# A different order of scores, maxima and half value products within a group of four heads

## The edit

Only the string `ORDER` differs. The counts of `s`, `m` and `v` in it are the same, and so is everything that each stands for.

```diff
-    ORDER = ("mmvsssmvvmssmvssmvssmvssmsmvssmvssmsm"
-             "vssmsvmssmvssmsvmssvmsmssvvmsssvvmmss"
-             "mvsmssvmssmvsmssvmssmvssmvssmsmvssmvv")
+    ORDER = ("mmvssmvssmvsmssmvssmvsmssmvsmssvmssmv"
+             "smssvmssmsvmssvmssvmssmvvsssmvvmssmsm"
+             "vvmsssmvmssvmssvmssmvssmvssmsvmsmssvv")
     LATE_ORDER = "ssvssv" * (KT - LAG) + "vv" * LAG
     assert [ORDER.count(x) for x in "smv"] == [KT * HG, GP * TQ * NQ + 1, 2 * KT]
```

## The computation

```python
q, k, v = x_norm @ wq + bq, ctx @ wk + bk, ctx @ wv + bv      # split into 16 heads of 16 channels
score = einsum('bhqd,bhkd->bhqk', q, k) / sqrt(16)
align = softmax(score, axis=-1)
ctx   = einsum('bhqk,bhkd->bhqd', align, v)
x = x + ctx @ wo + bo
x = x + ffn(layernorm(x))                                     # 256 -> 1024 -> 256, relu
```

## Baseline

| | before |
|---|---|
| median of 3 runs | 757.66 us |
| the profiled execution's own time | 758.89 us |
| its span | 756.8 us |
| TensorE (PE) busy | 739.0 us, 98% |
| VectorE (DVE) busy | 591.2 us, 78% |
| ScalarE (ACT) busy | 538.0 us, 71% |
| GpSimd (POOL) busy | 83.6 us, 11% |
| value products, L1231 | 252.8 us on PE |
| scores, L1211 | 229.0 us on PE |
| maxima's scores, L1193 | 217.9 us on PE |
| maxima, L953 | 482.9 us on DVE |
| exponentials, L806 | 441.7 us on ACT |

### Profiler output for the unedited kernel

How to read it: one execution, slowest core, us unless ns; L and a number is a source line. 1 busy time by engine, 2 the same in 40 slices (tenths; PEclk the granted TensorE clock), 3 DMA queues, 4 the chain that set the end, 5 groups by cost and what they waited for, 6 DMA issues and landing times.

```text
span 756.8 us, 14867 instructions
## 1 busy us (share of the span) xinstructions
PE 739.0 (98%) x6074; PEld 397.1 (52%) x6074; DVE 591.2 (78%) x789; ACT 538.0 (71%) x1000; POOL 83.6 (11%) x111
## 2 busy tenths in 40 slices
PE   5999999999999999999999999999999998999998
PEld 4754444444444444444444444444444444779988
DVE  2758889999999999999999999999997136754341
ACT  3612278888898888988888888888889865383450
POOL 5421214100000021000002100000210000062000
PEclk9999999999999999999999999999999999999999
DMA  9888780000101010010101001010100000030011
GB/s 234 212 164 227 192 299 10 23 23 8 31 2 32 22 40 23 8 31 2 32 23 39 25 6 31 2 32 2 39 6 4 10 1 9 14 105 1 29 36 49
DMA packets 23907, 39.30 MB, mean 52 GB/s; under 512 B 4731, under 2 KB 13764, under 8 KB 23840
## 3 DMA queue, kind: packets, MB, share of 16 engines
q1 hardware_dynamic: 21022, 33.97, 17.0%
q0 software_dynamic: 1792, 4.18, 1.9%
q10 hardware_dynamic: 1026, 0.21, 0.2%
HBM read 22.27 MB, written 13.50 MB: 47 GB/s over the span
## 4 chain that ended last, share of the span: by engine, by line
PE 93%; DVE 3%; DMA 2%; ACT 1%; issue 0%; SPq 0%; DVEq 0%; ACTq 0%
PE ps L1231 29%; PE ps L1211 22%; PE ps L1193 17%; PE ps L1303 3%; PE ps L1168 2%; PE ps L1268 2%; PE ps L1422 2%; PE ps L1420 2%; PE ps L1421 2%; PE ps L1400 2%; PE ps L1401 2%; PE ps L1405 2%; PE ps L1151 2%; PE ps L1157 1%; PE ps L1127 1%; DVE part_max L953 1%
## 5 line engine op out<-in xcount | busy, mean ns | idle before, releaser
L953 DVE TENSOR_REDUCE part_max<-ps 128x2 f32<-128x804 f32 x512 | 482.9, 990 | 38.2 <-PE ps L1193 30.5
L806 ACT ACTIVATE r_p<-ps 128x512 f32<-128x512 f32 (+1 forms) x832 | 441.7, 596 | 83.7 <-PE ps L1211 66.5
L1231 PE MATMUL ps<-r_p,v_all 128*32 128x256 f32 (+2 forms) x3200 | 252.8, 399 | 0.7 <-ACT r_c L786 0.3
L1211 PE MATMUL ps<-r_kq 50*128 50x512 f32 (+1 forms) x832 | 229.0, 458 | 1.7 <-ACT r_p L806 1.6
L1193 PE MATMUL ps<-r_kq 48*128 48x402 f32 x1024 | 217.9, 397 | 0.8 <-DVE part_max L953 0.8
L1211 PEld LDWEIGHTS ps<-r_kq 50*128 50x128 f32 (+1 forms) x832 | 107.4, 180 | 118.9 <-ACT r_p L806 91.2
L1193 PEld LDWEIGHTS ps<-r_kq 48*128 48x128 f32 x1024 | 99.5, 184 | 81.8 <-issue 44.7
L1231 PEld LDWEIGHTS ps<-r_p,v_all 128*32 128x32 f32 (+1 forms) x3200 | 68.0, 108 | 102.1 <-issue 66.0
L1095 DVE TENSOR_TENSOR hid<-r_c,hid 128x512 fp32r<-128x512 f32 x32 | 24.7, 780 | 35.9 <-ACT hid L852 35.7
L865 ACT ACTIVATE r_c<-ps,b_sb 128x512 f32<-128x512 f32 x32 | 21.9, 687 | 27.2 <-PE ps L1405 24.6
L1422 PE MATMUL ps<-w_high,hid 128*128 128x256 f32 x128 | 36.0, 281 | 0.0
(11 more groups left out here) (117 smaller groups left out, 467.2 us busy)
## 6 DMA issues: line engine op xcount, KB each, us to landing
r_kq<-q_terms SPq DMA_DIRECT2D x32, 192.0 KB, 3.6
r_kq<-k_terms SPq DMA_DIRECT2D x8, 600.4 KB
q_terms<-q_part SPq DMA_DIRECT2D x8, 512.0 KB, 4.5
k_terms<-k_part SPq DMA_DIRECT2D x4, 800.5 KB, 11.0
xs<-in_x SPq DMA_DIRECT2D x4, 512.0 KB, 12.0
q_terms<-q_part SPq DMA_DIRECT2D x8, 256.0 KB, 4.6
xs<-in_x POOLq DMA_DIRECT2D x1, 2048.0 KB, 12.2
out_x<-xs SPq DMA_DIRECT2D x16, 128.0 KB, 1.7
```

What stands on the lines that cost most here:

```text
L806: act.activation(probs[0:rows, s % PR, j, :], ps[0:rows, e % NE, :], ACT.Exp, scale=SCALE).then_inc(prob_s, 1)
L953: dve.reduce_max(part_max[:, unit % 2, :, j, t, quarter], ps[:, bank:bank + 2, 0:MW], AX.X).then_inc(max_s, 1)
L1211: pe.matmul(ps[0:rows, e % NE, :], kpack[half, pair, kt * P:kt * P + rows], qbuf[half, pair, :], start=True, stop=True).then_inc(score_s, 1)
L1231: last = pe.matmul(ps[j * COL:(j + 1) * COL, V_BANK, cols], v, probs[0:rows, s % PR, j, cols], start=(kt == 0), stop=(kt == KT - 1 and par ...
```

## On the chip

The kernel needs nearly the same time, 0.37% more.

The kernel after takes 761.57 us (median of 22 runs, 759.70 to 766.13), the kernel before 759.01 us in as many runs on the same chips (755.88 to 762.68). The ratio is 1.0037, with a 95% interval of 1.0024 to 1.005: slower by about 2.8 us. The profiled execution's span is 759.5 us, where it was 756.8 us.

The account below looks back on a forecast made before the run. It took TensorE's queue to set the pace, VectorE close behind; 15 groups gaining 0.25 us each gave 757.7 - 3.7 = 754.0 us, between 748 and 760 us.

Parts of the forecast that it names:

- TensorE's queue bounds the groups: In 15 of the 16 groups, TensorE's queue sets the pace: busy 33.09 of 33.15 us, with VectorE close behind.
- the `m` ahead of the long stretches of `s` and `v`: Before "vvsss" and "ssvv" (earlier "sssvv" right after "ssvv"), the m is blocked about 0.3 us less than before.
- the sum that gave 754.0 us: Over 15 groups, 0.25 us each: 3.7 us taken from 757.7 us.
- 0.25 us of it a group would reach the end: Of about 0.3 us less blocking, 0.25 us a group shortens the kernel, 15 x 0.25 = 3.7 us.
- The way to a slower kernel: Four s in a group's first pieces starve ScalarE, then block three banks 0.3 us a group: about 762 us; slower 0.20.

## Review

### Why the prediction was wrong

In the string, `s` is the score of one head over 128 keys for ScalarE, `m` a pair of scores from which VectorE takes a maximum, and `v` half a value product; TensorE writes `s` into three PSUM banks, which ScalarE empties, and `m` into two pairs of banks, which VectorE empties.

The main cause of the measured 2.8 us: in the first 11 letters of a group, the new order issues the fourth score directly behind the third, where the old one had an `m`, a `v` and an `m` between them. There ScalarE has just started again after 1.64 us without work, its first exponential (0.6 us) holds the bank that the fourth score needs, and TensorE's queue stands. The `v` that ran in that time before now comes behind the wait, and leaves ScalarE dry for 0.36 us. After 7.15 us of the group the old order has done six `v` and the new one five, with the same scores and maxima. The old order with only these 11 letters taken from the new one took 768.09 us against 758.67 us, ratio 1.012 (1.0073 to 1.0168). The new order with the old head took 758.23 us against 758.06 us, ratio 1.0003 (0.9983 to 1.0023): with the head put back these runs show no loss any more. Behind that stands a balance: in an ordinary group the old head takes back 0.22 us of the 0.29 us lost, and the 0.07 us that stay are made up in three groups in which the new string is 0.19 us faster than the old one.

The prediction, step by step:

- That TensorE's queue bounds the groups, at 33.15 us each: right for the end of the chain, but 33.15 us came from one window that was 0.27 us longer than its group. Over 14 groups the old order took 32.95 us and the new one 33.18 us.
- That the `m` ahead of the long stretches of `s` and `v` would be blocked about 0.3 us less a group: wrong, and this is the step that failed. It laid the two strings against VectorE's 0.977 us with fixed prices for `v`, `s` and `m`. There was nothing like 0.3 us to be had at those places. In the old order the `m` ahead of `ssvv` starts 0.06 us behind the `s` before it, so it was held for no longer than that. The `m` ahead of `sssvv` starts 0.55 us behind the second of two `v`, and an `s` in that place in the new order starts 0.55 us behind too. From 150 to 600 us the old order had three waits for VectorE, 0.8 us in all, in which TensorE had nothing left to run. They came from the reciprocals in three of the groups. The waits of the maxima's weight loads for VectorE, hidden ones included, rose from 26.4 to 32.6 us. And the sum that gave 754.0 us had no term for ScalarE's three banks, where the measured loss arose.
- That 0.25 us of it a group would reach the end, 3.7 us in all: over the 14 groups nothing did. With the head put back, they took 32.97 us each on average, against 32.95 us. What the new spacing did gain was 0.19 us in each of three groups, and it cost 0.07 us in each of the others.
- The way to a slower kernel, four scores early in a group behind a stretch without any, ScalarE starved and its banks blocked, 0.3 us a group and about 762 us: this is what happened in kind (0.23 us a group on average, 0.29 us in an ordinary one). It was named and given a chance of 0.20. That its time, about 762 us, lies so near the measured 761.57 us is in part luck: it stood on 757.7 us, the median of three runs, where 22 runs gave 759.01 us, so it had put the loss at over 4 us and the loss was 2.8 us. The chance was set low, though ScalarE's 46.7 us of waiting for scores and its 1.64 us gap at each head were there in the trace of before. The same pricing of each letter by ScalarE that was done for VectorE would probably have shown it: from the third to the fourth `s` the old order has 1.37 us of work, the new one goes on at once.

Halving the first two exponentials at the head, in one run of each order, confirms the mechanism from the other side: the new order gained 0.23 us a group by it, the old one nothing. Moving one `v` ahead of the fourth score removed that wait and gained only 0.04 us a group, since two new waits, for ScalarE and for VectorE, came a few letters later. What was lost is room for one value product under the exponentials, wherever the wait stands. That rule is argued from the counts of these orders and was not tested by itself.

The Trainium skill, in "Perfetto Trace Analysis" (Identifying Performance Opportunities, Identifying the Most-Contended Engine), says that the busy share of matmuls is a poor measure of how close TensorE is to its roofline. Here it does not even rank the orders: over 14 groups the new order with the `v` moved shows TensorE busy for 463.93 of 463.99 us, and the old one, 2.65 us faster, for 460.08 of 461.34 us.

### What to carry to other kernels

When an in-order queue feeds two consumers with few buffers each, price a new order against both, letter by letter, and begin where a consumer restarts from idle: there, see that enough other work stands between its first items, for the whole stretch in which it catches up and not only at its first wait. To even out one consumer's items gains only where the queue waits for that consumer with nothing left to run; count those waits before pricing the gain (here three, 0.27 us each). Compare how much of each kind is done at the same time into the period rather than single waits, since a wait that is removed can come back a few instructions later. Look at single periods too: an average over all of them can hide a loss in most and a gain in a few.

### What the runs showed of the hardware

- Two scores side by side, of two heads that lie in partitions from 0 and from 64, start 3 to 4 ns apart behind a `v` in most cases, and delay the queue by 0.34 us together (0.24 us where an `m` stands before and behind them). The Trainium skill, "TensorE: Matmul & The Clock Gate" (Part 3, The mechanism and Measured speedup vs the span model), says that matmuls in different row groups of the array overlap with starts about 4 ns apart; the trace agrees. A fixed price for an `s` is therefore wrong by what stands beside it.
- Of two half value products in a row, the second starts 0.456 us after the first; one followed by an `s` or an `m` and not preceded by another delays the queue by 0.569 us.
- A reciprocal of 128x64 on VectorE (0.54 us) between two maxima held TensorE's queue for 0.27 us in the old order, in three of its groups. The same three took 33.82 us with the old order under the new head (the others 33.54 us on average), and with the new order 33.18 us like the rest. That the reciprocal is the reason is read off the trace; no version without it was run.
